# A ninth table by one-hot products in halves 2, 4 and 6, a 4 KB descriptor ring, and another order of half 0, of the low parts and of the end

## The chip, the cores and the metric

The kernel runs on one core of a Trainium2 chip. The metric is the device time of one execution in microseconds; runs are compared by the medians of executions on the same chip.

## What is computed

A recommendation tower for 2048 samples. Each sample has 26 ids, one for each of 26 embedding tables of 128 columns, and a dense row of 128 numbers. The kernel looks the 26 rows up, takes all their dot products with one another and with the dense row, and runs three dense layers.

```python
e = jnp.stack([tbl_0[ids[:, 0]], tbl_1[ids[:, 1]], ..., tbl_25[ids[:, 25]]], axis=1)
sd = jnp.einsum('bfd,bd->bf', e, dense)
ss = jnp.einsum('bfd,bgd->bfg', e, e)
pairs = ss[:, iu, ju]                       # iu, ju: the 325 pairs f < g
z = jnp.concatenate([dense, sd, pairs], axis=1)
h = jnp.concatenate([z, dense], axis=1)
h = jnp.maximum(h @ W_top1 + b_top1, 0.0)   # 512 wide
h = jnp.maximum(h @ W_top2 + b_top2, 0.0)   # 256 wide
y = h @ W_top3
```

Of the tables one has 125000 rows, eight have 12500, nine have 1250 and eight have 1000. Table 24 has 1250.

## The kernel before

**Halves and tiles.** The batch is worked in eight halves of 256 samples, numbered 0 to 7 (`k` in the code), each of two tiles of 128 samples (`t` = 0, 1). Every engine has its own instruction stream, written out by hand, and the streams meet at semaphores. The order of the work is thus the order of the calls in the block of each engine: `half(k)` for k from 1 to 7, `first_half()` for half 0, and a part behind the last half that is called the end here.

**Two ways to look a row up.** Eighteen tables (`GATHERED`) are gathered: GpSimd's queue (POOL) issues one indirect DMA for each table and tile (`gather`, L352), 36 in a half, 288 in all, into one of two buffers `emb[:, t]`. TensorE (PE) turns them by transposes in five groups of up to four tables (`turn`, L400), and ScalarE (ACT), for the groups 1 and 3 of tile 1 VectorE (DVE), copies each group from PSUM to `embT`. The gathers of half k+1 into buffer t wait until half k's transposes have read it: DVE stages the next ids then (`stage_next`, L795). The other eight tables (`HOT`, 1000 rows each) stay in SBUF, split in a high and a low part. For one of them DVE makes eight one-hot chunks (`one_hot`, L800; 125 rows by 256 samples) and PE adds up sixteen products, high and low part of each chunk (`hot` and `look_up`, L372 and L386). There is room for the chunks of three tables (`UNITS`), so table n of a half waits until PE has done table n-3: `one_hot_again` (L808). The chunks of a half's first three tables are made in the half before (`one_hot_ahead`, L833). ACT copies the looked-up rows, two tables at a time, into `embT` (`hot_out`, L652).

**What follows in a half.** For each tile PE forms all dot products of a sample's 27 rows (`gram`, L412; eight banks of four groups, four PSUM banks in rotation), and DVE and ACT copy each bank out (`dots_out`, L822 and L665). The dot products of half k are written to HBM and read back in another order by the SyncE queue (SP) during half k+1 (`spill_dots`, `fetch_pairs`, L297 and L307), and layer 1 of half k runs in half k+1, layers 2 and 3 in half k+2. For these, high parts are made by ACT and low parts by DVE; `h1_lo_out` (L840) makes the four low parts of layer 1's result.

**Half 0** also loads and splits the eight hot tables and the weights. Each goes from HBM to one of three raw buffers (`load_job`, L257), ACT makes the high part and DVE the low part (`split`, L648 and L785), and the next load into the same buffer waits for that. The jobs `TJ`, `TJ+1`, `TJ+2` and `FOLD` are the weights of layers 2 and 1.

**The end.** The dot products of half 7 are not sent through HBM: PE turns them back (`back_into`, L447), DVE and ACT sort them (`pairs_from`, L619), PE turns them again (`pair_into`, L454), and the three layers of half 7 follow.

Of the kernel before, what the change touches and what calls it, by code (L numbers as in the profile page):

```python
# [50 lines left out]
GATHERED = [t for t in range(TABLES) if t not in HOT]  # L51
ORDER = GATHERED + HOT
NG, NH = len(GATHERED), len(HOT)
TGROUPS = [list(range(a, min(a + 4, NG))) for a in range(0, NG, 4)]
GR = len(TGROUPS)
# [58 lines left out]
def build(nc, ids_tiles, ids_hot, dense_t, tables, w1_dense, w1_pairs, b1, w2, b2, w3, spill, y):  # L114
# [4 lines left out]
    with ctx:  # L119
# [8 lines left out]
        ids_cast = sb("ids_cast", [128, NH * HALF], i32)  # L128
# [4 lines left out]
        onehot = sb("onehot", [128, UNITS, HOT_CH, HALF], f32r)  # L133
        hot_hi = sb("hot_hi", [HOT_K, NH, HOT_CH * D], f32r)
        hot_lo = sb("hot_lo", [HOT_K, NH, HOT_CH * D], f32r)
        row_id = sb("row_id", [128, HOT_CH])
        row_id_i = sb("row_id_i", [128, HOT_CH], i32)
# [58 lines left out]
        END_BACK = misc_ps + turn_ps  # L196
        END_PAIR, END_LAYER1 = misc_ps, [ps[:, 0:HALF] for ps in hot_ps + dots_ps]
# [3 lines left out]
        DOTS_PS = hot_ps + dots_ps  # L201
# [12 lines left out]
        def dots_bank(b, s):  # L214
            v = DOTS_PS[b % 4][32 * s:min(32 * s + 32, PACKED), :].rearrange("p (g c) -> p c g", g=4)
            return v[:, s * 32:s * 32 + COLS, :]
# [6 lines left out]
        TJ, NJ, FOLD = NH, len(jobs), len(jobs) - 1  # L223

        def landed(slot, through):

            return sum(32 if j < TJ else 16 for j in range(through + 1) if jobs[j][0] == slot)
# [11 lines left out]
        def _(sp):  # L239
            def load_cast(part, half, first=0):  # L240

                a, b = (first * HALF, UNITS * HALF) if part == 0 else (UNITS * HALF, NH * HALF)
# [12 lines left out]
            sources.append(w1_dense.rearrange("(a p) n -> p a n", a=2))  # L255

            def load_job(j):  # L257
# [6 lines left out]
                if j < TJ:  # L264
# [29 lines left out]
            for j in range(TJ, NJ):  # L294
                load_job(j)
# [49 lines left out]
        def _(pool):  # L345
            pool.iota(row_id_i[:, :], [[1, HOT_CH]], base=0, channel_multiplier=HOT_CH).then_inc(s_rowid, 1)
# [5 lines left out]
            def gather(k, t):  # L352
                if k is not None:
# [4 lines left out]
                for n, table in enumerate(GATHERED):  # L358
# [4 lines left out]
            for t in range(2):  # L363
                gather(None, t)
# [6 lines left out]
        def _(pe):  # L371
            def hot(k, n, first):  # L372

                b = n // 2
                if n % 2 == 0:
                    pe.wait_ge(hot_in, HB * k + b + 1)
# [645 lines left out]
```

## Time and profile before

| | us |
|---|---|
| median of 3 runs | 402.56 (401.42 to 405.51) |
| the profiled execution, its own time | 402.44 |
| its span, first to last instruction | 400.5 |

The profiled execution is 0.12 us under the median, and 1.94 us of it lie outside the span. Times of rows are counted from the span's start. A half has no mark of its own in the profile. It is read from PE: the products of the hot tables (L389) open it, transposes of tile 0 (L408) follow, then the dot products (L428), and so on; from half 2 on this repeats every 44.5 us.

### The profile page before, as it was taken

To read this page: it belongs to the slowest core of one execution; us is meant where nothing else is said; L and a number is where in the kernel's file an instruction comes from. 1 tells how busy PE (TensorE), PEld (TensorE's weight loads), DVE (VectorE), ACT (ScalarE), POOL (GpSimd) and SP (SyncE) were. 2 spreads that over 40 slices of the span, in tenths; PEclk is the share of its full clock that TensorE was granted. 3 is DMA by queue.
4 is the path that set the end of the run, shared out by engine and by line. 5 is a ranking of instruction groups with operands and counts; after the bars stand their busy time and mean duration, and the time that the engine had idled before them with its cause. 6 is when DMAs were issued, how large, how long until landed. Compare 5 with 4: busy or idle time off the path is not lost.

```text
span 400.5 us, 8371 instructions
## 1 busy us (share of the span) xinstructions
PE 360.1 (90%) x3001; PEld 350.2 (87%) x3001; DVE 283.0 (71%) x909; ACT 183.0 (46%) x494; POOL 278.1 (69%) x295
## 2 busy tenths in 40 slices
PE   0766849989999999999999999999999999999897
PEld 0755839969998999899998999899998999899797
DVE  5997487979588757958588757959497857914343
ACT  2345524145542736245532736155523745164542
POOL 6777777777777777777777777777777777775000
PEclk9999687999999999999999999999999999999999
DMA  7995511642354133431353134331354135331000
GB/s 193 264 242 180 182 54 53 177 120 87 93 140 142 58 89 106 121 123 52 106 145 133 55 93 120 101 123 55 105 139 137 56 94 134 89 122 47 13 2 1
DMA packets 39654, 43.53 MB, mean 109 GB/s; under 512 B 26709, under 2 KB 31086, under 8 KB 39615
## 3 DMA queue, kind: packets, MB, share of 16 engines
q1 hardware_dynamic: 30399, 24.12, 21.0%
q0 software_dynamic: 9216, 18.89, 16.8%
q8 instruction: 24, 0.39, 0.4%
q14 instruction: 15, 0.12, 0.1%
HBM read 38.13 MB, written 4.85 MB: 107 GB/s over the span
## 4 chain that ended last, share of the span: by engine, by line
PE 59%; DVE 31%; ACT 4%; DMA 3%; issue 2%; SPq 1%; DVEq 0%
DVE onehot L804 26%; PE misc_ps L471 15%; PE hot_ps L428 14%; PE dots_ps L428 14%; PE turn_ps L408 7%; PE hot_ps L389 4%; DMA h<-tbl 3%; DVE h_lo L783 2%; PE misc_ps L524 2%; ACT h_hi L646 1%; DVE hot_lo L783 1%; ACT embT L646 1%; DMA pairs_all<-w_pairs 1%; ACT dots L646 1%; PE hot_ps L471 1%
## 5 line engine op out<-in xcount | busy, mean ns | idle before, releaser
L359 POOL DMA_INDIRECT emb<-tbl,index x288 | 277.3, 963 | 89.3 <-issue 86.6
L804 DVE TENSOR_SCALAR onehot<-ids_cast,row_id 125x256 fp32r<-125x256 int32 x512 | 161.7, 383 | 16.9 <-PE hot_ps L389 12.5
L389 PE MATMUL hot_ps<-onehot,hot_hi 125*128 125x256 f32 x512 | 129.2, 292 | 23.3 <-DVE hot_lo L783 16.9
L389 PE MATMUL hot_ps<-onehot,hot_lo 125*128 125x256 f32 x512 | 125.4, 284 | 0.0
L389 PEld LDWEIGHTS hot_ps<-onehot,hot_hi 125*128 125x128 f32 x512 | 98.7, 193 | 29.1 <-issue 18.8
L389 PEld LDWEIGHTS hot_ps<-onehot,hot_lo 125*128 125x128 f32 x512 | 98.9, 193 | 0.0
L646 ACT ACTIVATE embT<-hot_ps 128x256 f32<-128x256 f32 x64 | 28.1, 520 | 89.5 <-PE hot_ps L389 89.5
L428 PE MATMUL hot_ps<-embT 128*122 128x104 f32 x512 | 63.2, 278 | 4.3 <-ACT embT L646 3.6
L428 PEld LDWEIGHTS hot_ps<-embT 128*122 128x122 f32 x512 | 60.5, 196 | 5.2 <-issue 3.6
L779 DVE COPY dots<-hot_ps 32x104 f32<-32x104 f32 x128 | 32.8, 256 | 43.1 <-PE hot_ps L428 41.5
L428 PE MATMUL dots_ps<-embT 128*122 128x104 f32 x512 | 61.2, 273 | 0.0
L428 PEld LDWEIGHTS dots_ps<-embT 128*122 128x122 f32 x512 | 58.8, 191 | 0.0
L646 ACT ACTIVATE embT<-turn_ps 128x512 f32<-128x512 f32 (+1 forms) x64 | 39.4, 652 | 28.4 <-PE turn_ps L408 28.2
L408 PE MATMUL turn_ps<-ident,emb 128*128 128x128 f32 x288 | 40.8, 277 | 8.3 <-DVE embT L779 4.9
L646 ACT ACTIVATE dots<-hot_ps 32x104 f32<-32x104 f32 (+1 forms) x128 | 31.8, 249 | 33.1 <-PE hot_ps L428 31.7
L408 PEld LDWEIGHTS turn_ps<-ident,emb 128*128 128x128 f32 x288 | 32.9, 144 | 10.8 <-issue 10.7
L779 DVE COPY dots<-dots_ps 32x104 f32<-32x104 f32 x128 | 32.8, 256 | 12.6 <-PE dots_ps L428 11.0
L646 ACT ACTIVATE dots<-dots_ps 32x104 f32<-32x104 f32 (+1 forms) x128 | 31.8, 249 | 14.6 <-PE dots_ps L428 13.1
L471 PE MATMUL misc_ps<-pairs_lo,w1p_hi 128*128 128x256 f32 (+1 forms) x84 | 23.7, 282 | 0.0
L471 PE MATMUL misc_ps<-pairs_hi,w1p_hi 128*128 128x256 f32 (+1 forms) x84 | 23.7, 282 | 0.0
L471 PE MATMUL misc_ps<-pairs_hi,w1p_lo 128*128 128x256 f32 (+1 forms) x84 | 23.5, 280 | 0.0
L783 DVE TENSOR_TENSOR h_lo<-h,h_hi 128x256 fp32r<-128x256 f32 x32 | 12.3, 420 | 11.1 <-ACT h_hi L646 11.0
(111 smaller groups left out, 328.2 us busy)
## 6 DMA issues: line engine op xcount, KB each, us to landing
ids_cast<-ids_hot SPq DMA_DIRECT2D x9, 640.0 KB, 4.4
spill<-dots SPq DMA_DIRECT2D x28, 169.0 KB
emb<-tbl,index POOLq DMA_INDIRECT x288, 2.5
ids_cast<-ids_hot SPq DMA_DIRECT2D x8, 384.0 KB, 3.7
dots<-tbl SPq DMA_DIRECT2D x3, 448.0 KB
pairs_all<-tbl SPq DMA_DIRECT2D x3, 448.0 KB
dense<-dense_t SPq DMA_DIRECT2D x9, 128.0 KB
h<-tbl SPq DMA_DIRECT2D x2, 448.0 KB
```

Of the source, the lines that this page charges most:

```text
L359: pool.indirect_dma_start(emb[:, t, n * D:(n + 1) * D], None, tables[table], bass.IndirectOffsetOnAxis(index[:, t, table:table + 1], 0)).t ...
L389: mm = nc.tensor.matmul(out, part[:, c * D:(c + 1) * D], onehot[0:HOT_K, unit, c, :], start=(c == 0 and part is high), stop=(c == HOT_CH - ...
L408: mm = nc.tensor.transpose(turn_ps[u % 2][:, m * 128:(m + 1) * 128], emb[:, t, n * D:(n + 1) * D], ident[:, :])
L428: mm = nc.tensor.matmul(out[:, :, 0:COLS], group.rearrange("d s r -> d (s r)")[:, 1:PACKED + 1], group[:, :, 0:COLS], start=True, stop=True)
L471: mm = nc.tensor.matmul(out, w, x, start=start and n == 0, stop=stop and n == len(terms) - 1)
L524: mm = nc.tensor.matmul(ps[:, a:a + 1], h2[:, c, a * 128:(a + 1) * 128], w3s[:, c:c + 1], start=(c == 0), stop=(c == M2 - 1))
L646: return nc.scalar.activation(out, in_, ACT.Copy)
L779: return nc.vector.tensor_copy(out, in_)
L783: return nc.vector.tensor_tensor(out, full, high, ALU.subtract)
L804: out = nc.vector.tensor_scalar(onehot[0:HOT_K, n % UNITS, c, :], ids, row_id[0:HOT_K, c:c + 1], None, ALU.is_equal)
```

## The change

- Table 24, of 1250 rows, is kept in SBUF too: ten chunks of 125 rows, a high and a low part. In halves 2, 4 and 6 (`NINE`) it is looked up by one-hot products as table 8 of the half, with ten one-hot chunks on DVE and twenty products on PE, and these halves gather 17 tables for each tile. In the other halves it is gathered as before, as the last one. POOL issues 282 gathers in place of 288.
- The table is loaded in two parts of 125 by 640 numbers into the raw buffer `h1` (jobs `FOLD+1` and `FOLD+2`); SP issues the first at the end of half 0, behind the ids of half 2, and the second in half 1 ahead of `fetch_pairs`. ACT and DVE split the first part at the start of half 1 and the second after half 1's table 4.
- The ids of the ninth table are loaded with those of the hot tables in every half (768 KB in place of 640 KB a half).
- The SBUF that POOL's DMA descriptors take is set to 4096 bytes of each partition, where the default is 16384.
- Half 0: the splits of layer 1's weights come later, among the copies of the dot products, and the one-hot chunks for half 1 come earlier.
- Low parts: `h1_lo_out` stands behind all one-hot chunks of a half; before, two parts stood ahead of the first table made there and two behind it.
- End: three quarters of half 7's products with the dense rows move ahead of the last two transposes, layer 3 of half 6 moves behind the back transposes, and PSUM banks are given out in another way for it.

```diff
+NINTH, NINTH_ROWS = 24, 1250
+NINTH_CH = NINTH_ROWS // HOT_K
+GATHERED = [t for t in range(TABLES) if t not in (*HOT, NINTH)] + [NINTH]
+NINE = (0, 0, 1, 0, 1, 0, 1, 0)
...
         # SP, load_next(k)
                 if k:
                     spill_dots(k - 1)
+                    if k == 1:
+                        load_job(FOLD + 2)
                     fetch_pairs(k - 1)
-                sp.wait_ge(onehot_ready, NH * (k + 1))
+                sp.wait_ge(onehot_ready, tables_before(k + 1))
                 load_cast(1, k + 1)
                 if k < NHALF - 1:
-                    sp.wait_ge(onehot_ready, NH * (k + 1) + UNITS)
+                    sp.wait_ge(onehot_ready, tables_before(k + 1) + UNITS)
                     load_cast(0, k + 2)
+                if k == 0:
+                    load_job(FOLD + 1)
...
         # PE, hot(k, n) and half(k)
+                else:
+                    pe.wait_ge(split_lo, FOLD + 3)
+                    look_up(out, ninth_hi, ninth_lo, n, NINTH_CH).then_inc(hot_done, 1)
...
-                for n in range(NH):
+                for n in range(NH + NINE[k]):
                     hot(k, n, False)
...
         # PE, last half and end
                 if last:
-                    turn_and_layer2(k, 1, q, M1 - 1)
+                    turn(k, 1, 0, 2)
+                    layer2(q, 0, 0, M1)
+                    turn(k, 1, 2, 4)
+                    layer2(q, 1, 0, M1)
+                    pe.wait_ge(dense_split, NHALF)
...
+                    for m in range(M1 - 1):
+                        product(END_LAYER1[m], terms1(m, 0), stop=False)
+                    turn(k, 1, 4, GR)
                 gram(k, 1)
-                if last:
-                    layer3(q)
...
         # ACT, first_half and half(k)
                 turn_out(0, 0, 4, GR)
-                split(TJ + 1)
                 hot_out(0, 3)
                 act.wait_ge(split_lo, TJ)
-                dots_out(0, 0, {3: lambda: split(TJ + 2), 4: lambda: dense_hi_out(0)})
+                dots_out(0, 0, {3: lambda: split(TJ + 1), 5: lambda: dense_hi_out(0)})
                 turn_out(0, 1, 0, GR)
-                split(FOLD)
-                dots_out(0, 1)
+                dots_out(0, 1, {2: lambda: split(TJ + 2), 7: lambda: split(FOLD)})
...
+                if k == 1:
+                    split(FOLD + 1)
                 if p >= 0:
                     layer1_hi(p, 0)
                     layer1_hi(p, 1)
-                for b in range(HB):
+                for b in range(HB + NINE[k]):
                     hot_out(k, b)
+                    if k == 1 and b == 1:
+                        split(FOLD + 2)
...
         # DVE, first_half
-                split(TJ + 1)
-                dots_out(0, 0, {3: lambda: split(TJ + 2)}, {b: (b - 4, 1) for b in range(4, GB)})
+                one_hot_ahead(0, 4)
+                dots_out(0, 0, {4: lambda: split(TJ + 1)}, {b: (4 + b, 1) for b in range(GB)})
+                for g in range(GR):
+                    if TURNS[GR + g] == "v":
+                        turn_copy(dve, copy, 0, 1, g)
+                        one_hot_ahead(*((12, 2) if g == 1 else (14, 4)))
+                dense_lo_out(0)
+                stage_next(0, 1)
+                dots_out(0, 1, {3: lambda: split(TJ + 2), 5: fold_dense_weights},
+                         {b: (18 + i, 1) for i, b in enumerate((0, 1, 2, 6))})
+                one_hot_ahead(22, 2)
+                split(FOLD)
...
         # DVE, half(k)
+                if k == 1:
+                    split(FOLD + 1)
+                for n in range(UNITS, NH + NINE[k]):
+                    one_hot_again(k, n)
+                    if k == 1 and n == UNITS + 1:
+                        split(FOLD + 2)
                 if p >= 0:
-                    h1_lo_out(p, 0)
-                    h1_lo_out(p, 1)
-                one_hot_again(k, UNITS)
-                if p >= 0:
-                    h1_lo_out(p, 2)
-                    h1_lo_out(p, 3)
-                for n in range(UNITS + 1, NH):
-                    one_hot_again(k, n)
+                    for i in range(M1):
+                        h1_lo_out(p, i)
...
-    nc = _bacc.Bacc("TRN2", target_bir_lowering=False, num_devices=1)
+    nc = _bacc.Bacc("TRN2", target_bir_lowering=False, num_devices=1, dynamic_dma_scratch_size=4096)
```

Three places show how the instructions stand now. The first is VectorE from the last weights of half 0 to the one-hot chunks of half 1. Before, the fourth `dots` copy pair of tile 1 and all that follows it read:

```order
L779 COPY dots<-dots_ps 32x26x4 x2
L804 TENSOR_SCALAR onehot<-ids_cast,row_id 125x256
L779 COPY dots<-hot_ps 32x26x4 x2
L804 TENSOR_SCALAR onehot<-ids_cast,row_id 125x256
L779 COPY dots<-hot_ps 32x26x4 x2
L804 TENSOR_SCALAR onehot<-ids_cast,row_id 125x256
L779 COPY dots<-dots_ps 32x26x4 x2
L804 TENSOR_SCALAR onehot<-ids_cast,row_id 125x256
L779 COPY dots<-dots_ps 32x26x4 x2
L804 TENSOR_SCALAR onehot<-ids_cast,row_id 125x256 x41
```

The same stretch of VectorE now, where `w1p_lo` and `w1d_lo` are low parts of layer 1's weights and L934 adds the two copies of its dense rows:

```order
L832 TENSOR_TENSOR w1p_lo<-h,w1p_hi 105x512
L828 COPY dots<-dots_ps 32x26x4 x2
L828 COPY dots<-hot_ps 32x26x4 x2
L934 TENSOR_TENSOR pairs_all<-pairs_all 128x512
L828 COPY dots<-hot_ps 32x26x4 x2
L828 COPY dots<-dots_ps 32x26x4 x2
L854 TENSOR_SCALAR onehot<-ids_cast,row_id 125x256
L828 COPY dots<-dots_ps 32x26x4 x2
L854 TENSOR_SCALAR onehot<-ids_cast,row_id 125x256 x2
L832 TENSOR_TENSOR w1d_lo<-pairs_all,w1d_hi 128x512
L929 MEMSET pairs_all 128x256
L832 TENSOR_TENSOR ninth_lo<-h,ninth_hi 125x640
```

Weights that were split ahead of tile 1's dot products now lie among them, the last two chunks that half 1 is given ahead come behind them, and a part of the ninth table stands in front of half 1's own chunks (16 chunks, the second part and 24 chunks follow).

The second place is SyncE's queue over the same time, before (`ids_cast` is the ids of the hot tables, `spill` the dot products in HBM):

```order
L271 DMA pairs_all<-w_dense 128x2x512
L244 DMA ids_cast<-ids_hot 128x1280
L244 DMA ids_cast<-ids_hot 128x768
L248 DMA dense<-dense_t 128x256
L304 DMA spill<-dots 26x26x64 x4
```

And now; `h<-tbl` is the ninth table on its way to the raw buffer:

```order
L303 DMA pairs_all<-w_dense 128x2x512
L274 DMA ids_cast<-ids_hot 128x1536
L274 DMA ids_cast<-ids_hot 128x768
L298 DMA h<-tbl 112x640
L298 DMA h<-tbl 13x640
L278 DMA dense<-dense_t 128x256
L336 DMA spill<-dots 26x26x64 x4
L298 DMA h<-tbl 112x640
L298 DMA h<-tbl 13x640
```

The ninth table's first part stands behind the second load of ids, which waits until the last chunk given ahead to half 1 has been made.

The third place is TensorE from the last transposes of half 7 on, before:

```order
L408 MATMUL turn_ps<-ident,emb 128x128 x2
L471 MATMUL misc_ps<-h_hi,w_hi 128x256
L471 MATMUL misc_ps<-h_hi,w_lo 128x256
L471 MATMUL misc_ps<-h_lo,w_hi 128x256
L428 MATMUL hot_ps<-embT 122x4x26 x8
L428 MATMUL dots_ps<-embT 122x4x26 x8
L428 MATMUL hot_ps<-embT 122x4x26 x8
L428 MATMUL dots_ps<-embT 122x4x26 x8
L524 MATMUL misc_ps<-w3s,h 128x1 x4
L449 MATMUL misc_ps<-ident,dots 128x122 x8
L449 MATMUL turn_ps<-ident,dots 128x122 x5
```

And now, from the last of the products with the dense rows on:

```order
L512 MATMUL misc_ps<-dense_hi,w1d_hi 128x256
L512 MATMUL misc_ps<-dense_hi,w1d_lo 128x256
L512 MATMUL misc_ps<-dense_lo,w1d_hi 128x256
L449 MATMUL turn_ps<-ident,emb 128x128 x2
L469 MATMUL dots_ps<-embT 122x4x26 x8
L469 MATMUL turn_ps<-embT 122x4x26 x8
L469 MATMUL dots_ps<-embT 122x4x26 x8
L469 MATMUL turn_ps<-embT 122x4x26 x8
L490 MATMUL turn_ps<-ident,dots 128x122 x8
L490 MATMUL dots_ps<-ident,dots 128x122 x5
L565 MATMUL misc_ps<-w3s,h 128x1 x4
```

Nine products with the dense rows and the last three of layer 2 stand ahead of the last two transposes, nothing stands between these and the dot products, and layer 3 of half 6 (`w3s`) has gone behind the back transposes.

## Rows read from the trace of the kernel before

**Rows 1.** The page: the chain of work that ended last, by engine.

```profile
PE 59%; DVE 31%; ACT 4%; DMA 3%; issue 2%; SPq 1%; DVEq 0%
```

**Rows 2.** Windows: half 3; busy of PE, PEld, DVE, ACT, POOL, clock, DMA share, GB/s.

```profile
156.50:201.00 44.50, 43.45 (x374) 42.59 (x374) 33.15 (x111) 21.32 (x60) 33.82 (x36) 1.00 0.36 105
```

**Rows 3.** The page's groups: busy, mean ns of one, idle before and its releaser.

```profile
L359 POOL DMA_INDIRECT emb<-tbl,index x288 | 277.3, 963 | 89.3 <-issue 86.6
...
L779 DVE COPY dots<-dots_ps 32x104 f32<-32x104 f32 x128 | 32.8, 256 | 12.6 <-PE dots_ps L428 11.0
```

**Rows 4.** Timeline of POOL: last gather of half 0, and of half 6.

```profile
50.15 0.94 POOL L359 DMA_INDIRECT emb<-tbl,index  x1 [0.30 <-issue]
...
322.04 0.94 POOL L359 DMA_INDIRECT emb<-tbl,index  x1 [0.30 <-issue]
```

**Rows 5.** DMA issues: out<-in, queue, count, KB each, median us from issue to landing.

```profile
ids_cast<-ids_hot SPq DMA_DIRECT2D x9, 640.0 KB, 4.4
...
emb<-tbl,index POOLq DMA_INDIRECT x288, 2.5
```

**Rows 6.** Timeline of PE in half 0: start, duration, what [idle before <-releaser].

```profile
41.78 3.60 PE L428 MATMUL hot_ps<-embT 128*122 128x104 f32 x16 [3.08 <-ACT embT L646]
...
51.44 1.04 PE L408 MATMUL turn_ps<-ident,emb 128*128 128x128 f32 x8
...
58.59 1.51 PE L408 MATMUL turn_ps<-ident,emb 128*128 128x128 f32 x6 [4.92 <-DVE embT L779]
60.64 3.60 PE L428 MATMUL hot_ps<-embT 128*122 128x104 f32 x16 [0.53 <-DVE embT L779]
```

**Rows 7.** Windows: two stretches of dot products in half 0, columns as in rows 2.

```profile
41.80:47.50 5.70, 5.70 (x28) 5.70 (x29) 2.12 (x7) 1.42 (x6) 4.18 (x6) 0.50 0.75 253
...
64.70:69.30 4.60, 4.60 (x45) 4.60 (x45) 4.26 (x15) 2.58 (x11) 3.38 (x5) 1.00 0.18 53
```

**Rows 8.** Timeline of DVE: the one-hot chunks made in half 1; low parts in half 3.

```profile
71.63 12.53 DVE L804 TENSOR_SCALAR onehot<-ids_cast,row_id 125x256 fp32r<-125x256 int32 x40 [0.72 <-PE hot_ps L389]
...
157.53 0.76 DVE L783 TENSOR_TENSOR h_lo<-h,h_hi 128x256 fp32r<-128x256 f32 x2 [0.74 <-ACT h_hi L646]
...
160.51 0.75 DVE L783 TENSOR_TENSOR h_lo<-h,h_hi 128x256 fp32r<-128x256 f32 x2
```

**Rows 9.** Timeline of PE: first and last table and first transposes of halves 1 and 3.

```profile
69.37 0.36 PE L389 MATMUL hot_ps<-onehot,hot_hi 125*128 125x256 f32 x1
...
84.22 0.38 PE L389 MATMUL hot_ps<-onehot,hot_hi 125*128 125x256 f32 x1 [0.27 <-DVE onehot L804]
...
86.23 1.04 PE L408 MATMUL turn_ps<-ident,emb 128*128 128x128 f32 x8
...
156.00 0.36 PE L389 MATMUL hot_ps<-onehot,hot_hi 125*128 125x256 f32 x1
...
173.26 1.04 PE L408 MATMUL turn_ps<-ident,emb 128*128 128x128 f32 x8
```

**Rows 10.** Timelines of SP, ACT and DVE: one 512 KB load of weights and its two splits.

```profile
36.49 0.38 SPq L271 DMA_DIRECT2D pairs_all<-w_pairs  x1
...
40.02 1.06 ACT L646 ACTIVATE w1p_hi<-pairs_all 128x1024 fp32r<-128x1024 f32 x1 [3.92 <-DMA pairs_all<-w_pairs]
...
41.21 1.27 DVE L783 TENSOR_TENSOR w1p_lo<-pairs_all,w1p_hi 128x1024 fp32r<-128x1024 f32 x1 [3.52 <-ACT w1p_hi L646]
```

**Rows 11.** The page: GB/s moved in each of 40 slices of 10 us.

```profile
GB/s 193 264 242 180 182 54 53 177 120 87 93 140 142 58 89 106 121 123 52 106 145 133 55 93 120 101 123 55 105 139 137 56 94 134 89 122 47 13 2 1
```

**Rows 12.** Timeline of PE, end of half 7: last transposes, dot products, back transposes.

```profile
376.18 0.38 PE L408 MATMUL turn_ps<-ident,emb 128*128 128x128 f32 x2
...
377.08 0.32 PE L428 MATMUL hot_ps<-embT 128*122 128x104 f32 x1 [0.17 <-issue]
...
385.38 1.02 PE L449 MATMUL misc_ps<-ident,dots 122*128 122x122 f32 x8 [0.45 <-DVE ys L779]
```

**Rows 13.** The chain that ended last: layer 3 of half 6 ahead of the back transposes.

```profile
384.12 0.82 PE misc_ps L524 x8
```

More of the change, by code:

```diff
@@ L50, with row_groups, group_rows_through, tables_before @@
 HOT = [6, 8, 10, 11, 17, 19, 21, 25]
-GATHERED = [t for t in range(TABLES) if t not in HOT]
+NINTH, NINTH_ROWS = 24, 1250
+NINTH_CH = NINTH_ROWS // HOT_K
+GATHERED = [t for t in range(TABLES) if t not in (*HOT, NINTH)] + [NINTH]
 ORDER = GATHERED + HOT
 NG, NH = len(GATHERED), len(HOT)
-TGROUPS = [list(range(a, min(a + 4, NG))) for a in range(0, NG, 4)]
-GR = len(TGROUPS)
+NINE = (0, 0, 1, 0, 1, 0, 1, 0)
+def row_groups(k):
+    count = NG - NINE[k]
+    return [list(range(a, min(a + 4, count))) for a in range(0, count, 4)]
+def group_rows_through(k, g):
+    return sum(len(row_groups(i)[g]) for i in range(k + 1))
+def tables_before(k):
+    return NH * k + sum(NINE[:k])
+def copies_before(k):
+    return HB * k + sum(NINE[:k])
+GR = (NG + 3) // 4
 GB = JT // 4
@@ L222, in build, with chunk_place @@
         jobs.append((1, 128, H1, w1d_hi[:, :], w1d_lo[:, :]))
-        TJ, NJ, FOLD = NH, len(jobs), len(jobs) - 1
+        TJ, FOLD = NH, len(jobs) - 1
+        HALF9 = NINTH_CH * D // 2
+        jobs += [(2, HOT_K, HALF9, ninth_hi[:, i * HALF9:(i + 1) * HALF9], ninth_lo[:, i * HALF9:(i + 1) * HALF9])
+                 for i in range(2)]
+        def chunk_place(n, c):
+            return n % UNITS * HOT_CH + c if c < HOT_CH else UNITS * HOT_CH + c - HOT_CH
         def landed(slot, through):
-            return sum(32 if j < TJ else 16 for j in range(through + 1) if jobs[j][0] == slot)
+            return sum(32 if j < TJ or j > FOLD else 16 for j in range(through + 1) if jobs[j][0] == slot)
         def staged(eng, j):
@@ L255, in _ @@
             sources.append(w1_dense.rearrange("(a p) n -> p a n", a=2))
+            for i in range(2):
+                sources.append(tables[NINTH].rearrange("(p c) d -> p (c d)", c=NINTH_CH)[:, i * HALF9:(i + 1) * HALF9])
             def load_job(j):
@@ L293, in _ @@
             sp.dma_start(b2s[:, :], b2).then_inc(s_consts, 16)
-            for j in range(TJ, NJ):
+            for j in range(TJ, FOLD + 1):
                 load_job(j)
@@ L357, in gather @@
                 pool.nop(nofuse=True)
-                for n, table in enumerate(GATHERED):
+                for n, table in enumerate(GATHERED[:NG - NINE[k]]):
                     pool.indirect_dma_start(
@@ L672, in dots_out @@
                     for s in (2, 3):
-                        out = copy(dots_part(t, b, s), dots_bank(b, s))
+                        out = copy(dots_part(t, b, s), dots_bank(2 * k + t, b, s))
                     out.then_inc(dots_a, 1)
@@ L798, in stage_next, with one_hot @@
                 stage(t, 2 * k + t + 2)
[L800 removed]
+            def one_hot(n, chunks=None):
                 ids = ids_cast[0:HOT_K, n * HALF:(n + 1) * HALF]
[L803 to L806 removed]
+                count, first = (HOT_CH, 0) if n < NH else (NINTH_CH, HOT_CH)
+                for c in chunks or range(count):
+                    out = nc.vector.tensor_scalar(onehot[0:HOT_K, chunk_place(n, c), :], ids,
+                                                  row_id[0:HOT_K, first + c:first + c + 1], None, ALU.is_equal)
+                if c == count - 1:
                     out.then_inc(onehot_ready, 1)
             def one_hot_again(k, n):
[L810 removed]
+                dve.wait_ge(hot_done, tables_before(k) + n - UNITS + 1)
                 one_hot(n)
@@ L827, in dots_out @@
                     for s in (0, 1):
-                        out = copy(dots_part(t, b, s), dots_bank(b, s))
+                        out = copy(dots_part(t, b, s), dots_bank(2 * k + t, b, s))
                     out.then_inc(dots_v, 1)
```

112 lines of the change are left out of this document (51 added, 61 removed).

## The prediction

> **What bounds the kernel now.** I read the chain of waits first: TensorE holds 59% of it and VectorE 31% [rows 1], so the question is where the one hands over to the other. The window of half 3 answers for a steady half: TensorE is busy 43.45 of 44.50 us at full clock, VectorE 33.15 and POOL 33.82 [rows 2]. POOL's figure misleads, since an issue gap stands behind each gather: 0.963 busy and 86.6/288 = 0.30 idle make 1.26 us a gather [rows 3]. Its timeline confirms it: from the last gather of half 0 at 50.15 to that of half 6 at 322.04 [rows 4] 216 gathers took 271.89 us, 1.259 each or 45.3 a half, with nothing waited for. POOL is thus as slow as TensorE, and only its lead keeps it off the path: a gather lands 2.5 us behind its issue [rows 5], so half 6 is complete at 324.5, which is about where TensorE reaches it. Then the two places that the change touches. In half 0 TensorE stands 3.08 us before tile 0's dot products and 4.92 us before tile 1's last transposes [rows 6], and at 41.8 it works at a clock of 0.50 (1.2 GHz), 28 matmuls in 5.70 us, where at 64.7 it does 45 in 4.60 at 1.00 [rows 7]. While hot tables are looked up, VectorE sets the pace: 40 chunks took 12.53 us, 0.3132 each, with no wait between [rows 8], and TensorE's last table waited for the last of them [rows 9].
>
> **The sum, part by part**, against the profiled execution's 402.44 us, which is 0.12 under the median.
>
> *C, the ninth table in halves 2, 4, 6.* In half 1 the lookups took 86.23 - 69.37 = 16.86 us [rows 9]: 2.26 until table 0 was done and a place was free [rows 8, 9], 12.53 for 40 chunks, 0.06, and 2.01 for the last table's 16 products (0.126 each). With 50 chunks and 20 products in the last table it is 2.26 + 15.66 + 0.06 + 2.51 = 20.5. Before, such a half took 17.26, read from half 3 (156.00 to 173.26) [rows 9]. Two transposes go, 1.04/8 = 0.13 each [rows 6]: 20.5 - 17.26 - 0.26 = +2.98 a half, **+8.9** for three. From below, if VectorE ceased to hold TensorE up: 148 products are 18.6 us, +1.1 a half, +3.3. From above, +3.64 a half if the transposes' going gains nothing, +10.9. I take the rows' own pace, since the chunks are the same instruction.
>
> *B, low parts behind the chunks.* Half 3 has its four parts, 2 x 0.76 and 2 x 0.75, among the first tables [rows 8] and takes 0.40 longer to its first transposes than half 1, which has none. Behind the chunks they lie beside transposes and dot products, where VectorE has room (33.15 of 44.50 [rows 2]). Halves 3, 5, 7: **-1.2**; for 2, 4, 6 it is in C already. From above 0, if what waits for the low parts comes later by as much.
>
> *A, half 0 and the start of half 1.* The ids grow by 128 KB, which at 264 GB/s [rows 11] is 0.5 us. The 512 KB of layer 1's weights arrive late: issued at 36.49, split by ACT only at 40.02 (1.06) and by VectorE at 41.21 (1.27) [rows 10], and tile 0's dot products stood behind that. They now start near 40.1 and, at full clock, end near 47 where it was 51.44 [rows 6]. Tile 1's cannot follow as much earlier: its last gather is issued at 50.15 and lands at 52.65 [rows 4, 5], so that transposes and copy put the dot products at 53.6 instead of 60.64 [rows 6]. That is 7.0 won. They took 69.37 - 60.64 = 8.73 [rows 6, 9], partly at half clock. At that length they end at 62.4; wholly at full clock, 64 matmuls at 4.60/45 [rows 7] are 6.5, say 6.8 with the waits, and they end at 60.4. I take 62.4: between 47 and 53.6 TensorE has 18 transposes, some 2.3 us of work, and before a like gap (4.92 idle ahead of six transposes [rows 6]) preceded a slow stretch.
>
> On this the Trainium skill (TensorE: Matmul & The Clock Gate, "What's actually happening") says that the throttled clock is the default and that activity releases it, which speaks for the half clock here. The slow stretch behind the idle time in half 0 agrees [rows 6, 7]; by it the dot products end at 62.4, and were the rule not to bite, at 60.4.
>
> What follows takes most of the 7.0 back. VectorE must copy the last bank (2 x 0.256 [rows 3]), then make the last two chunks given ahead: with the folding, two weight splits and the copies between, it finishes near 64.2. Only then may SP issue the ids (0.4, as [rows 10]) and the ninth table's first part, whose two issues take 0.76. The part has 320 KB; loads took 2.5 us (a gather) to 4.4 (640 KB of ids) to land [rows 5], I take 3.5 from the first of its issues: 68.1. ACT splits 640 columns in 1.06 x 640/1024 = 0.66, VectorE in 1.27 x 640/1024 = 0.79 [rows 10]: 69.8 with the hand-overs. Eight chunks more, 2.5, and table 3 can start at 72.3. TensorE, starting at 62.4 with three tables at 1.95 (16 products at 0.122, a little under the last table's rate), wants it at 68.3: 4.0 us of a new wait, and queued behind it are all later tables. The second split stands behind table 4's chunks and waits for ACT, which must first copy out tables 2 and 3: VectorE is through with it near 77.7. Then 24 chunks, 7.5, and the last table, 2.0: first transposes of half 1 near 87.2, where it was 86.23 [rows 9]: **+1.0**. Lower end: full clock (-2.0) and landing after 2.5 (-1.0), -2.0 together with rounding; upper end: half clock behind the new wait and landing after 4.4, +3.5.
>
> *D, six gathers fewer.* 6 x 1.259 = 7.6 us leave POOL, and none of it leaves the path, as TensorE comes later by more. What is left: no more waiting for half 6's gathers, and in the last halves POOL now waits for TensorE's transposes, beside which chunks could run quicker. No row shows a pause of POOL in which chunks are made, so the bounds are 0 and -1.5, and I take the middle, **-0.7**. The 4 KB ring I cost at nothing: two gathers are on their way at once (2.5 us against 1.26 [rows 3, 5]); its bound is a rival below.
>
> *E, the end.* Nine products with the dense rows move ahead of the last two transposes (at 376.18 [rows 12]), where TensorE has no idle time to fill: 9 x 0.12 = +1.1. Three products of layer 2 filled the time between those transposes and the dot products at 377.08 [rows 12], while the copy ran; now it is empty, +0.4. The wait of 0.45 before the back transposes [rows 12] and layer 3 of half 6, 0.82 [rows 13], leave the path: -1.3. Three products are left for later, +0.36. **+0.55**, from -0.9 (the nine find a gap) to +1.5 (the 0.45 stays and the sorting is late).
>
> 8.9 - 1.2 + 1.0 - 0.7 + 0.55 = +8.55: 411.0 us.
>
> **The rivals.**
>
> *The gain in half 0 survives* (ninth part early, or the clock stays up): A between -2 and -4.5, the second figure being the floor that POOL sets, since tile 1 of half 1 cannot be complete before 52.65 + 36 x 1.259 = 98.0 [rows 3 to 5]. For it: 7.0 us are won before the new wait. Against: the last bank's copy must come before the 24th chunk, and this before the load. With -3.8 it gives 406.2.
>
> *Lookups bound by TensorE, faster than before.* From half 3 on POOL falls idle for part of each half (34 gathers take 42.8 us), the chunks beside the idle time run faster, and from 0.25 us a chunk on (2.0/8) VectorE no longer holds TensorE up. A table then costs 1.95: halves 3, 5, 7 take 15.6 instead of 17.26, -5.0 for three; halves 2, 4, 6 take 148 x 0.122 = 18.05, which less 17.26 and 0.26 is +0.5, +1.6 for three. With A at -1.9, E at +0.55 and D's -0.2 for half 6: 397.5. For it: POOL is the only engine besides TensorE and VectorE that works through the lookups. Against: 0.3132 held through 40 chunks, and POOL's lead grows by only some 2 us a half.
>
> *The small ring slows every gather.* A pair of halves has 70 gathers, and TensorE's pair is 2 x 44.5 + 2.98 - 0.4 = 91.6 us; from 91.6/70 = 1.31 us a gather on POOL decides. At 1.40 its queue ends near 5 + 282 x 1.40 = 400, and behind it come the 26 us that lie behind the last transposes (402.44 - 376.18): 426. For it: a quarter of the room. Against: the gathers' 0.30 gaps are issue, not waits [rows 3].
>
> **How the numbers follow.** The forecast, 411.0, has a chance of 0.68; half 0's gain 0.18, faster lookups 0.08, slow gathers 0.06. The forecast's own range is 407 to 415. The stated range, 404.0 to 416.5, takes in most of the first rival (406.2) and the upper bounds of A and C, and leaves out 397.5 and 426. A change of 1% either way, 4 us, is about what a measurement tells from none: faster 0.08 (the second rival), same 0.15 (most of the first), slower 0.77.
>
> **What would show it.** In half 1 TensorE waits 2 to 5 us for chunks behind VectorE's split of the ninth table: if not, A is wrong. Tile 1's dot products start near 53.6 at 0.50. Lookups take near 20.5 us in halves 2, 4, 6 and 16.9 in 3, 5, 7: at 18 and 15.6 the second rival holds. Gathers stay at a mean of 963 ns with 0.30 between, and POOL shows waits for TensorE late in the run: if the mean is above 1.0, the ring counts. A median under 406.6 makes the forecast wrong.

## The result, and the profile after

The change makes the kernel slower: 415.97 us in the median of four runs (415.12 to 418.51), against 402.52 before; the ratio is 1.0339, 95% interval [1.0306, 1.0372]. The forecast was 411.0 with a range of 404.0 to 416.5. The direction and the two large groups of terms hold; one term, the start of half 1, came out 4.1 us larger than worked out, and that puts the result above the forecast's own 407 to 415 and near the upper edge of the stated range.

The profiled execution has a span of 414.1 us, 13.6 over that of before. TensorE's timeline shows where, by its first product of a half and its first transposes. For half 1, with the last of the dot products of half 0 ahead of it (columns as in [rows 6]):

```profile
51.99 1.73 PE L449 MATMUL turn_ps<-ident,emb 128*128 128x128 f32 x6 [3.29 <-DMA emb<-tbl,index]
54.25 3.60 PE L469 MATMUL hot_ps<-embT 128*122 128x104 f32 x16 [0.53 <-DVE embT L828]
...
63.36 0.36 PE L430 MATMUL hot_ps<-onehot,hot_hi 125*128 125x256 f32 x1
...
76.17 0.58 PE L430 MATMUL hot_ps<-onehot,hot_hi 125*128 125x256 f32 x1 [6.81 <-DVE onehot L854]
...
84.33 0.39 PE L430 MATMUL hot_ps<-onehot,hot_hi 125*128 125x256 f32 x1 [2.64 <-DVE onehot L854]
...
91.34 0.93 PE L449 MATMUL turn_ps<-ident,emb 128*128 128x128 f32 x7
...
116.74 0.36 PE L430 MATMUL hot_ps<-onehot,hot_hi 125*128 125x256 f32 x1
```

Half 0 is faster: half 1 starts at 63.36 where it started at 69.37 [rows 9], 6.0 us won. All of it and 5.1 more is lost before the first transposes of half 1, at 91.34 instead of 86.23. Most of that are two waits for one-hot chunks, 6.81 before table 3 and 2.64 before table 5. Where these come from stands in the chain of waits; its columns are the start, the time and what ran:

```profile
64.90 0.68 DVE onehot L854 x2
65.58 0.60 DVE w1d_lo L832
66.19 0.24 SPq L298
66.42 0.04 issue
66.47 5.40 DMA h<-tbl
71.90 0.04 issue
71.95 0.74 ACT ninth_hi L693
72.72 0.05 DVEq L836
72.77 0.04 issue
72.82 0.83 DVE ninth_lo L832
73.64 2.48 DVE onehot L854 x8
76.12 0.04 issue
76.17 3.64 PE hot_ps L430 x16
79.83 0.69 ACT embT L693 x2
80.51 0.61 ACT ninth_hi L693
81.17 0.04 issue
81.22 0.83 DVE ninth_lo L832
82.05 7.24 DVE onehot L854 x24
```

It reads as the prediction has it: the last chunk given ahead, SP's issue, the load (`h<-tbl`, 5.40), both splits, eight chunks, and only then table 3. Its 16 products take 3.64 us where a table's 16 otherwise take about 2; the clock of that stretch was 0.50, as the windows show (columns as in [rows 2]). That is the rest of the loss in half 1. The rows after it are the lookups of half 2 (nine tables) and of half 3 (eight), and the whole of halves 3 and 4:

```profile
76.20:79.40 3.20, 3.20 (x15) 3.20 (x16) 2.32 (x8) 0.00 (x0) 2.59 (x3) 0.50 0.47 133
...
116.74:136.98 20.24, 18.66 (x151) 18.03 (x150) 17.66 (x58) 5.17 (x12) 15.64 (x16) 1.00 0.46 117
...
164.00:180.94 16.94, 16.16 (x131) 15.58 (x130) 14.90 (x48) 4.51 (x10) 12.80 (x14) 1.00 0.44 116
164.00:208.20 44.20, 43.29 (x375) 42.54 (x374) 33.62 (x110) 21.31 (x59) 33.52 (x36) 1.00 0.37 107
...
208.22:255.78 47.56, 45.67 (x394) 44.76 (x392) 36.21 (x120) 21.79 (x61) 33.30 (x36) 1.00 0.36 99
```

The lookups take 20.2 us with the ninth table and 16.9 without; half 3, 44.50 before [rows 2], takes 44.20, and a nine-table half 47.56. From the start of half 2 to that of half 7 it is 230.8 us (116.74 to 347.55) instead of 222.7 (111.62 to 334.35), +8.1. Half by half, the three with nine tables are 2.9, 3.0 and 2.9 us longer, halves 3 and 5 are 0.3 and 0.4 shorter. POOL waits now, as its list of waits shows (us in total, times, longest):

```profile
POOL emb L396 <- issue: 84.7, 278, 0.3
POOL emb L396 <- DVE index L828: 9.2, 3, 3.9
```

The second line is new: three times the gathers of an odd half stood up to 3.9 us until TensorE had read the buffer. Together, along TensorE's path: half 0 -6.0; half 1 up to its transposes +11.1 (27.98 us instead of 16.86); halves 2 to 6 +8.1; the lookups of half 7 -0.3; from half 7's first transposes to the end 49.6 instead of 49.0, +0.65. That is 13.6, the whole difference.

### The profile page after: what moved, and what is told of

Same layout as the page of the kernel before. It is cut to its first block, busy times and chain, and to the rows that moved or that the text cites. A ratio compares the mean times of both kernels' runs of the same rounds, so it can differ in the third digit from the quotient of the medians.

```text
span 414.1 us, 8522 instructions
## 1 busy us (share of the span) xinstructions
PE 368.0 (89%) x3055; PEld 357.6 (86%) x3055; DVE 295.2 (71%) x941; ACT 186.1 (45%) x502; POOL 274.1 (66%) x290
## 4 chain that ended last, share of the span: by engine, by line
PE 62%; DVE 19%; POOL 8%; issue 5%; DMA 3%; ACT 2%; SPq 0%; DVEq 0%; POOLq 0%; ACTq 0%
DVE onehot L854 17%; PE misc_ps L512 15%; PE dots_ps L469 12%; PE hot_ps L469 12%; PE hot_ps L430 12%; POOL emb L396 8%; PE turn_ps L449 7%; ACT embT L693 2%; PE misc_ps L565 2%; DMA h<-tbl 1%; DMA emb<-tbl,index 1%; PE turn_ps L469 1%; PE turn_ps L512 1%; PE hot_ps L512 1%; DVE dots L828 0%
## 5 line engine op out<-in xcount | busy, mean ns | idle before, releaser
L396 POOL DMA_INDIRECT emb<-tbl,index x282 | 273.2, 969 | 95.7 <-issue 84.7
L854 DVE TENSOR_SCALAR onehot<-ids_cast,row_id 125x256 fp32r<-125x256 int32 x542 | 171.5, 384 | 21.3 <-PE hot_ps L430 16.8
L430 PE MATMUL hot_ps<-onehot,hot_hi 125*128 125x256 f32 x512 | 132.0, 297 | 30.2 <-DVE hot_lo L832 15.2
L430 PE MATMUL hot_ps<-onehot,hot_lo 125*128 125x256 f32 x512 | 128.4, 290 | 0.0
L693 ACT ACTIVATE embT<-hot_ps 128x256 f32<-128x256 f32 (+1 forms) x70 | 29.9, 511 | 101.2 <-PE hot_ps L430 86.3
L469 PE MATMUL hot_ps<-embT 128*122 128x104 f32 x480 | 57.7, 274 | 1.9 <-ACT embT L693 1.3
L469 PEld LDWEIGHTS hot_ps<-embT 128*122 128x122 f32 x480 | 55.3, 192 | 2.6 <-issue 1.0
L693 ACT ACTIVATE embT<-turn_ps 128x512 f32<-128x512 f32 (+2 forms) x64 | 39.1, 652 | 28.6 <-PE turn_ps L449 28.5
L828 DVE COPY dots<-dots_ps 32x104 f32<-32x104 f32 x128 | 32.8, 256 | 15.2 <-PE dots_ps L469 13.6
L693 ACT ACTIVATE dots<-hot_ps 32x104 f32<-32x104 f32 x120 | 29.8, 249 | 29.5 <-PE hot_ps L469 28.1
L512 PE MATMUL misc_ps<-h_hi,w_hi 128*128 128x256 f32 x56 | 17.5, 312 | 1.5 <-DVE h_lo L832 1.5
```

Source lines behind the costliest of these rows:

```text
L396: pool.indirect_dma_start(emb[:, t, n * D:(n + 1) * D], None, tables[table], bass.IndirectOffsetOnAxis(index[:, t, table:table + 1], 0)).t ...
L430: mm = nc.tensor.matmul(out, part[:, c * D:(c + 1) * D], onehot[0:HOT_K, chunk_place(n, c), :], start=(c == 0 and part is high), stop=(c = ...
L469: mm = nc.tensor.matmul(out[:, :, 0:COLS], group.rearrange("d s r -> d (s r)")[:, 1:PACKED + 1], group[:, :, 0:COLS], start=True, stop=True)
L512: mm = nc.tensor.matmul(out, w, x, start=start and n == 0, stop=stop and n == len(terms) - 1)
L693: return nc.scalar.activation(out, in_, ACT.Copy)
L828: return nc.vector.tensor_copy(out, in_)
```

## The experiments

The theory at the outset: the loss is the ninth table's, 8.8 us for its lookups and 11.1 in half 1 for its load and splits, and the new orders of half 0 and of the low parts are a gain beside it. Experiments 1 to 4 ran on one chip, 5 to 8 on a second and 9 and 10 on a third, where the kernel before had medians of 403.56, 403.11 and 402.60 us; each ratio is against the kernel before on the same chip.

**1. Without the ninth table.**

```diff
-NINE = (0, 0, 1, 0, 1, 0, 1, 0)
+NINE = (0, 0, 0, 0, 0, 0, 0, 0)
-                if k == 0:
-                    load_job(FOLD + 1)
-                    if k == 1:
-                        load_job(FOLD + 2)
-                    split(FOLD + 1)
-                        split(FOLD + 2)
```

> The changed kernel without the ninth table: nothing of it is loaded, split or looked up, and all halves gather 18 tables; the 4 KB ring and the orders of half 0, of the low parts and of the end stay. Theory (the loss is the ninth table's, 8.8 us for its lookups and 11.1 in half 1 for its load): half 1 starts near 63.4 and takes 16.9 us to its first transposes, so that it and the low parts win about 8 us, until TensorE waits for POOL near the end, where 288 gathers land no sooner than 371: 395 to 398 us. Rival (the other orders or the ring lose as much as the table): 402 to 408 us.

Measured: 405.42 us in ten runs, ratio 1.0031 [0.9999, 1.0063]. The theory failed here: without the table the kernel is no faster than before it. The profile still has half 1 start early, at 63.98, and reach its first transposes at 80.88, 5.3 us ahead of before. But half 2 starts only at 110.03, and TensorE's list of waits has a line that before had not, the second here:

```profile
PE hot_ps L426 <- DVE hot_lo L824: 14.0, 4, 10.2
PE turn_ps L445 <- DMA emb<-tbl,index: 10.8, 9, 2.8
```

Nine times the transposes waited for gathers, 10.8 us in all. The first of these, 2.8 us, lies in half 0, where the changed kernel has one too; the other eight, 8.0 us, lie in halves 1 to 5. In half 1 a wait of 1.84 us was followed by a stretch at a lower clock, 0.51 from 97.90 to 101.30, and TensorE's busy time from the first transposes on was 25.89 us instead of 24.00. POOL's last gather stands at the end of an unbroken queue, later than the last of before by about as much as the kernel's end:

```profile
371.56 0.94 POOL L392 DMA_INDIRECT emb<-tbl,index  x1 [0.30 <-issue]
```

That gave a second theory: TensorE and POOL bound the halves alike. 36 gathers at 1.26 us are 45.3 us, TensorE's part of an eight-table half is 44, so what TensorE wins early it would give back waiting for gathers. Experiments 5 to 8 and 10 test it. The 405.42 us lie in the rival's 402 to 408, but not for the rival's reason, as experiment 5 shows.

**2. The ninth table's load earlier, its second split later.**

```diff
                 load_cast(1, k + 1)
+                if k == 0:
+                    load_job(FOLD + 1)
                 if k < NHALF - 1:
                     sp.wait_ge(onehot_ready, tables_before(k + 1) + UNITS)
                     load_cast(0, k + 2)
-                if k == 0:
-                    load_job(FOLD + 1)
...
-                    if k == 1 and b == 1:
+                    if k == 1 and b == HB - 1:
                         split(FOLD + 2)
...
-                    if k == 1 and n == UNITS + 1:
+                    if k == 1 and n == NH - 1:
                         split(FOLD + 2)
```

> The changed kernel with the ninth table's first part issued by SP ahead of the second load of ids instead of behind it, and its second part split after half 1's last table instead of after table 4. Theory (half 1 waits for the load and the second split): the wait of 6.8 us before table 3 and that of 2.6 before table 5 go, first transposes of half 1 near 82 instead of 91.3, 405 to 408 us. Rival (half 1 would wait for its gathers anyway, or the clock and not the waits makes half 1 long): first transposes earlier, but half 2 starts as before, 413 to 416 us.

Measured: 408.25 us, just above the 405 to 408 expected, ratio 1.0110 [1.0063, 1.0158]. VectorE's timeline shows the new order at work:

```profile
65.78 0.76 DVE L832 TENSOR_TENSOR ninth_lo<-h,ninth_hi 125x640 fp32r<-125x640 f32 x1
66.46 12.21 DVE L854 TENSOR_SCALAR onehot<-ids_cast,row_id 125x256 fp32r<-125x256 int32 x40
```

The first split waits for nothing, and 40 chunks follow without a break. The load had been issued at 60.19, and ScalarE, without a wait, took the part up at 63.64:

```profile
60.19 0.79 SPq L298 DMA_DIRECT2D h<-tbl  x2
63.64 0.74 ACT L693 ACTIVATE ninth_hi<-h 125x640 fp32r<-125x640 f32 x1
```

The two long waits of half 1 are gone, its first transposes come at 80.74, and half 2 starts at 108.01 instead of 116.74: these 8.7 us are the difference of the two spans, 414.1 and 405.4 (by the two ratios it is 2.3%, 9 us). About 2 us of the gain went again: half 1 takes 27.3 us from first transposes to end, 25.4 in the changed kernel. In that stretch TensorE waits 0.8 us for gathers and 0.6 us longer for ScalarE's copies, one of which now stands behind the second split; the rest is not traced.

**3. One chunk for the ninth table.**

```diff
-                one_hot(n)
+                one_hot(n, [NINTH_CH - 1] if n == NH else None)
...
-            return n % UNITS * HOT_CH + c if c < HOT_CH else UNITS * HOT_CH + c - HOT_CH
+            return n % UNITS * HOT_CH + c % HOT_CH
```

> The changed kernel with one one-hot chunk made for the ninth table instead of ten; TensorE still does its 20 products, on chunks of another table, so the ninth table's rows are left out of the result. Theory (VectorE's chunks set the pace of the lookups): lookups of halves 2, 4 and 6 take 18.1 us instead of 20.5, 408 to 410 us. Rival (TensorE's 20 products or POOL set it): they stay at 20 to 20.5, 414 to 416 us.

Measured: 414.29 us, ratio 1.0243 [1.0187, 1.0299], the rival's time, but not its lookups: those of half 2 take 19.2 us, between the two. The profiled execution, which has half 2 start 2.3 us later than the changed kernel (119.05 against 116.74), is shorter by 3.7 us from there on, three times some 1.2.

```profile
119.05 0.36 PE L430 MATMUL hot_ps<-onehot,hot_hi 125*128 125x256 f32 x1
...
138.23 0.38 PE L449 MATMUL turn_ps<-ident,emb 128*128 128x128 f32 x2
```

My 18.1 was the wrong sum: it let TensorE work through 148 products without a wait, though the first eight tables are held up by their own chunks and take 16.9 us whatever the ninth costs. Behind them come 20 products, 2.4 us, and that is 19.2 or 19.3. So of the 3.3 to 3.6 us by which a nine-table lookup is longer, some 2.3 are products and 1.0 to 1.3 chunks that are late: ten take 3.1 us, and table 7's products, beside which they are made, only 2.0. In the changed kernel the wait stands ahead of the ninth table:

```profile
134.51 0.36 PE L430 MATMUL hot_ps<-onehot,ninth_hi 125*128 125x256 f32 x1 [0.90 <-ACT embT L693]
```

The view names ScalarE, whose copy ended at 134.33; the chunks, 50 in a row from 119.00 on, ended at 134.41, and without nine of them the wait is gone. So the wait was for VectorE.

**4. The small ring alone.**

```diff
-num_devices=1)
+num_devices=1, dynamic_dma_scratch_size=4096)
```

> The kernel before with a descriptor ring of 4 KB and nothing else changed. Theory: gathers at a mean of 963 ns with 0.30 between as before, no difference, 401.5 to 403.5 us. Rival (a small ring holds the gathers up): a mean above 1.0 us or waits between gathers, and since gathers land just in time in half 6, 404 us or more.

Measured: 403.81 us in ten runs, 0.3 above the range expected, on a chip where the kernel before itself had 403.56; ratio 1.0009 [0.9974, 1.0044]. Gathers had a mean of 956 ns, 963 before [rows 3]:

```profile
L359 POOL DMA_INDIRECT emb<-tbl,index x288 | 275.2, 956 | 89.4 <-issue 85.6
```

The rival of a slow ring is out.

**5. POOL relieved, and nothing else.** To no_ninth's edits:

```diff
-                for n, table in enumerate(GATHERED[:NG - NINE[k]]):
+                for n, table in enumerate(GATHERED[:NG - (k > 0)]):
```

> The changed kernel without the ninth table, as in no_ninth, and in halves 1 to 7 the gathers of table 24 left out (17 a tile instead of 18; TensorE still turns the rows of half 0 that lie in its place, so the rows of table 24 are left out of the result). TensorE's and VectorE's work is that of no_ninth. Theory (POOL's pace of 1.26 us a gather was no_ninth's bound, and hid what half 0 and the low parts win): waits for gathers in halves 2 to 7 go, half 7 starts near 327 instead of 337.9, 394 to 397 us. Rival (the new orders themselves cost what they win, as no_ninth suggests): 402 us or more.

Measured: 394.83 us, ratio 0.9797 [0.9776, 0.9817]. TensorE and VectorE do what they do in no_ninth; 14 gathers fewer are worth 10.6 us between the spans (404.2 and 393.6), 2.3% or 9 us by the two ratios. Half 7 starts at 327.10. The windows of halves 3 and 4 stand here, first of no_ninth:

```profile
154.65:200.43 45.78, 43.52 (x375) 42.53 (x374) 33.25 (x110) 21.35 (x59) 34.82 (x36) 1.00 0.38 102
200.43:246.79 46.36, 43.56 (x375) 42.54 (x374) 33.19 (x110) 21.43 (x59) 35.39 (x36) 1.00 0.38 101
```

and then of skip_gather:

```profile
150.82:194.89 44.07, 43.27 (x375) 42.52 (x374) 33.10 (x110) 21.38 (x59) 33.40 (x36) 1.00 0.39 104
194.89:238.96 44.07, 43.27 (x376) 42.53 (x374) 33.31 (x110) 21.36 (x59) 33.41 (x36) 1.00 0.39 104
```

TensorE's busy time in a half is the same to 0.3 us; the length goes from 45.8 and 46.4 to 44.1. TensorE's floor, its waits for VectorE's chunks included, is thus 44.1 us a half, POOL's with 36 gathers 45 to 46. The second theory holds.

**6. The low parts alone**, on the kernel before.

```diff
-                if p >= 0:
-                    h1_lo_out(p, 0)
-                    h1_lo_out(p, 1)
-                one_hot_again(k, UNITS)
-                if p >= 0:
-                    h1_lo_out(p, 2)
-                    h1_lo_out(p, 3)
-                for n in range(UNITS + 1, NH):
+                for n in range(UNITS, NH):
                     one_hot_again(k, n)
+                if p >= 0:
+                    for i in range(M1):
+                        h1_lo_out(p, i)
```

> The kernel before with the four low parts of layer 1's result behind all one-hot chunks, nothing else changed. Theory (halves are bound by POOL and TensorE alike): lookups 0.4 us shorter in halves 2 to 7, and TensorE waits for gathers instead: 402 to 404 us, no difference. Rival (TensorE alone bounds a half, as the prediction's part B has it): 6 x 0.43 = 2.6 us less, 399.5 to 401 us.

Measured: 402.93 us in ten runs, ratio 0.9996 [0.9973, 1.0019]. The lookups did get shorter, 16.7 us in half 3 (158.22 to 174.94) where it was 17.26 [rows 9], and the time did not, which speaks against the rival's 2.6 us. But what took the gain back is not shown here: in the profiled execution half 0, which the edit does not touch, ended 2.6 us later than before (half 1 starts at 71.96), and at half 7's first transposes 0.2 of this was left (351.80 against 351.57), with one wait of 0.4 us for gathers in half 6. Along this one profile TensorE did win what the rival says, and that POOL holds the kernel in the others is argued from experiment 5.

**7 and 8. The ninth table in half 2 alone, and the end as before.** To early_late's edits, the first line; to that the old end (the products with the dense rows and layer 3 where they were, the old banks):

```diff
-NINE = (0, 0, 1, 0, 1, 0, 1, 0)
+NINE = (0, 0, 1, 0, 0, 0, 0, 0)
```

```diff
-                    for m in range(M1 - 1):
-                        product(END_LAYER1[m], terms1(m, 0), stop=False)
-                    turn(k, 1, 4, GR)
+                    turn_and_layer2(k, 1, q, M1 - 1)
                 gram(k, 1)
+                if last:
+                    layer3(q)
...
+            for m in range(M1):
+                product(END_LAYER1[m], terms1(m, 0), stop=False)
```

> early_late with the ninth table looked up in half 2 alone (36 gathers in halves 4 and 6 again, 286 in all). Theory (a nine-table half costs TensorE 3.0 us and saves POOL 2.5, and the later of the two sets the end): half 2 starts near 108 as in early_late, half 7 near 333 instead of 338.8, TensorE waits for few gathers, 400 to 402.5 us. Rival (POOL again holds halves up as in no_ninth once two nine-table halves are gone): 404 to 406 us.

> nine_one with the end as before the change (the products with the dense rows in the shadow of the sorting, layer 3 of half 6 ahead of the back transposes, the old PSUM banks). Theory (the new end costs the 0.65 us by which it is longer from half 7's first transposes on): 49.0 us from there to the last instruction instead of 49.6, 0.5 to 0.8 us less than nine_one. Rival (the new end is no slower, the 0.65 is a wait for gathers): the same 49.6, or longer than nine_one.

Measured: 402.75 us, ratio 0.9981 [0.9958, 1.0004], for the one, a little above the range expected, and 401.83 us, ratio 0.9967 [0.9941, 0.9993], for the other, twelve runs each. Waits for gathers are 7.5 and 4.3 us, of which 3.7 and 3.6 lie in half 0, and half 7 starts at 335.59 and 333.64, near the 333 expected and the 334.35 of before. The two floors meet: less of the ninth table than three halves, and its load out of the way, and the kernel is back at the time of before. From half 7's first transposes (352.51 and 350.49) to the last instruction (spans of 402.2 and 399.7 us) the new end takes 49.6 us and the old one 49.2: the new end costs 0.4, a little under the 0.5 to 0.8 expected. The rest of the 0.9 us between the medians is not traced, and the intervals overlap.

**9. The first load early, the second split where it was.** Experiment 2 without its last two edits.

> The changed kernel with the ninth table's first part issued ahead of the second load of ids, as in early_late, but with its second part split after table 4 as in the changed kernel. Theory (both parts hold half 1 up, the first because its load comes 5.4 us behind the ids on SP's queue, the second because TensorE has used up its lead when VectorE waits for it): the wait of 6.8 us before table 3 goes, that before table 5 stays at 2 to 4 us, first transposes of half 1 near 87 to 88, 411 to 413 us. Rival (the first load alone is the cause): first transposes near 82, 408 us as in early_late.

Measured: 413.49 us, ratio 1.0255 [1.0227, 1.0283], a little over the range. The wait before table 3 is down to 0.41 us; that before table 5 is now the long one, longer than the 2 to 4 us expected:

```profile
74.34 0.36 PE L430 MATMUL hot_ps<-onehot,hot_hi 125*128 125x256 f32 x1 [0.41 <-DVE onehot L854]
80.96 0.58 PE L430 MATMUL hot_ps<-onehot,hot_hi 125*128 125x256 f32 x1 [4.47 <-DVE onehot L854]
```

The second split was late because its own load was: SP issued it behind the four writes of half 0's dot products (68.57 to 72.53), and ScalarE waited for it to land, VectorE for ScalarE.

```profile
72.53 1.31 SPq L298 DMA_DIRECT2D h<-tbl  x2
76.81 0.74 ACT L693 ACTIVATE ninth_hi<-h 125x640 fp32r<-125x640 f32 x1 [2.17 <-DMA h<-tbl]
77.65 0.83 DVE L832 TENSOR_TENSOR ninth_lo<-h,ninth_hi 125x640 fp32r<-125x640 f32 x1 [3.46 <-ACT ninth_hi L693]
```

From the start of half 1 to its first transposes it is 28.0 us in the changed kernel, 23.2 here (65.69 to 88.90) and 18.2 in early_late (62.50 to 80.74). Moving the first load is worth 4.8, moving the second split behind all chunks, where its load has had time to land, another 5.0, in which the clock of 0.50 behind the new wait (80.90 to 84.00) has a part. In this order they are two causes of like size; the later second split alone was not run.

**10. Halves 2 and 4, with the old end.** `NINE = (0, 0, 1, 0, 1, 0, 0, 0)`, otherwise as nine_one_oldend.

> nine_one_oldend with the ninth table looked up in halves 2 and 4 (284 gathers). Theory (TensorE and POOL bound the halves alike, and with one nine-table half they are level): TensorE's 3.0 us more come out as 1.5 to 3, since few waits for gathers are left to lose, 403 to 405 us. Rival (POOL is still the bound with 286 gathers): 2 gathers fewer save 2.5 us, 399 to 401 us.

Measured: 403.65 us in eleven runs, ratio 1.0026 [1.0007, 1.0044], by the two ratios 0.6% over nine_one_oldend, 2.4 us. The profiled execution took 406.22, 2.6 over the median; in it half 7 starts at 338.47 instead of 333.64, part of it from half 1 (half 2 starts 1.8 us later), and TensorE waits for no gathers after half 0. So with two nine-table halves POOL no longer holds TensorE up there, and the second costs TensorE more than it gives back. Of the counts that were run, no half (with the new end only), one, two and three, one is nearest the level point. The best kernel, nine_one_oldend, is faster than before by 0.3%, at the limit of what was measured.

## Why the prediction came out as it did

- *What bounds the kernel.* The prediction saw both queues at one pace (45.3 us a half for POOL, 44.5 for TensorE) and the just-in-time landing in half 6, and then worked the sum out for TensorE alone. For the changed kernel that was right: POOL waits for TensorE there. For the parts by themselves it was not: experiments 1 and 5 show that half 0's 6.0 us can't come out while all halves gather 18 tables, and in experiment 6 the low parts' gain did not come out either. The floor that POOL sets was named in the first rival only.
- *C and B, halves 2 to 7.* Forecast +8.9 and -1.2, together +7.7; measured +8.7 in halves 2, 4 and 6 and -0.9 in 3, 5 and 7, +7.8. Lookups of 20.5 and 16.9 us were forecast, 20.2 to 20.6 and 16.9 came. Experiment 3 divides the ninth table's lookups: 2.3 us of products and 1.0 to 1.3 of late chunks. So VectorE's chunks do set the length, as the sum has it, but without the ninth table's own chunks a lookup would be only that 1.0 to 1.3 shorter.
- *A, the start.* The chain came as described, link by link; +1.0 was forecast and +5.1 measured. Tile 1's dot products start at 54.25 (forecast 53.6) at a clock of 0.50 and end at 63.36 (62.4). On this the Trainium skill's rule (TensorE: Matmul & The Clock Gate, "What's actually happening"), that activity releases a throttled clock, agrees with the trace again, and behind the new wait of 6.81 us as well, where the clock is 0.50 until 79.4 and 1.00 from 79.5 on. The mis-sized term is the load: taken as 3.5 us from the first of its issues, it took 5.9 (65.99 to 71.87). In early_late, issued at 60.19 with no ids ahead, the part was there when ScalarE came to it at 63.64. So 3.45 us is the most that the load takes there, and what it shared the queue with in the changed kernel was left out: 384 KB of ids directly ahead, and 128 KB of dense rows and the dot products close behind. No run tells these apart. That is 2.4 of the 4.1 us; 1.0 is the later end of half 0's dot products, 0.4 the later 24th chunk, and the rest small sums in the second split. A thus fell outside its own bounds of -2.0 to +3.5. The total stayed inside the stated range because that also left room for the upper bound of C, which C did not use, and so the range held in part by luck.
- *D, six gathers fewer.* Forecast -0.7; measured nothing along TensorE's path. There was no wait for half 6's gathers to lose: before, TensorE's list of waits names none. POOL does pause, up to 3.9 us, but only after the lookups (at 229.96 in half 4, whose lookups end at 228.76), so no chunk of them runs beside the pause. The second rival, lookups freed by it, fell with this.
- *E, the end.* Forecast +0.55; measured +0.65 in the changed kernel and 0.4 between experiments 7 and 8.
- *The ring.* Costed at nothing; experiment 4 shows no difference.

Gathers take longer than 0.94 us now and then. In no_ninth their mean was 977 ns,

```profile
L392 POOL DMA_INDIRECT emb<-tbl,index x288 | 281.4, 977 | 89.4 <-issue 86.9
```

14 ns over that of before, and 288 x 14 ns are 4.0 us, about what its last gather is later (371.56 against 367.21). As POOL is the floor there, such a spread goes straight into the time. The traces show where most of it lies: beside VectorE's `TENSOR_TENSOR` instructions, nearly all of them the subtractions that make low parts, as here in half 7 of no_ninth:

```profile
352.40 1.42 DVE L824 TENSOR_TENSOR h_lo<-h,h_hi 128x256 fp32r<-128x256 f32 x4
353.13 1.89 POOL L392 DMA_INDIRECT emb<-tbl,index  x1 [0.30 <-issue]
```

The 49 gathers of no_ninth that ran beside such an instruction had a mean of 1.12 us, 20 of them over 1.0; the 234 that ran beside none had 0.946. Before the change these means were 1.01 (53 gathers, 7 over 1.0) and 0.949. That would make up the 14 ns. Experiment 6, which moves four of these instructions in a half, had 14 gathers over 1.0 us beside them. But 27 of the 49 took no longer than 0.95, no experiment was made for this, and the cause stays open.

## What to carry to other kernels

Where two engines run at one pace, a sum along one of them tells only half: work out each engine's floor for a stage, and take the later of the two after every part of the change. Moving work from one to the other pays only up to the point where they are level, which here was one half of eight, not three. A load put into a busy queue costs more than its own time (5.9 us here, at most 3.45 with no ids ahead), and it belongs where its landing has cover, not between a last result and the next stage's first.

## What the runs showed of the hardware

- A quarter of the descriptor room changed nothing: means of 956 to 977 ns a gather in all kernels with it, 963 and 966 in the two without.
- TensorE's busy time hides how near it stands to another bound: 43.3 to 43.6 us a half in experiment 5's two kernels, in halves of 44.1 and of 46.4 us.
- 0.30 us of issue behind each gather of 0.94 make POOL the bound of a half in which its busy share is only 76% (35.39 of 46.36).
- Gathers beside a VectorE `TENSOR_TENSOR` took 1.12 us in the mean and those beside none 0.946 in no_ninth, 1.01 and 0.949 before.
